# Writing out the two pair loops of a fused attention layer on every engine

### Which function is being tuned?

```python
x = x + attn_a(layernorm(x))      # causal softmax attention, B, T, D = 4, 256, 256
x = x + ffn(layernorm(x))         # per-token int8 quantization, 256 x 256 weight
x = x + attn_b(layernorm(x))      # rope, slots of 64 by cumulative logsumexp, gated output
x = x + ffn(layernorm(x))

# attn_a, for batch b and head h
logits = q @ k.T * rsqrt(128) + causal mask
out = softmax(logits) @ v, all heads, @ w_o + b_o

# attn_b
A = tril(q @ k.T * scale)
ok = enz * (A @ es); qv = softmax(ok)
o = tril((qv * enz) @ es.T) @ v
out = (rms_norm(o) * g_norm_weight * silu(g)), all heads, @ Wo.T
```

### Which lines change?

Every loop over pairs, on SyncE, GpSimd, ScalarE, VectorE and TensorE and in both attentions, becomes a Python loop. The bodies are unchanged and are emitted seven times, with the pair as a constant: addresses and semaphore values are then constants of the instructions, and there is no counter and no branch. For pair 0 the conditions `isinstance(x, int) and x == 0` in the bodies now hold, so that waits on the batch before the first are not emitted. The order of the work on every engine is the same.

```diff
--- before.py
+++ after.py
@@ -324,7 +324,7 @@
             sp.dma_start(ws2[0:RANK, :], b_ws2).then_inc(small_ld, 16)
             sp.dma_start(ws2[BIAS_ROW:BIAS_ROW + 1, :], b_bs2.rearrange("(o n) -> o n", o=1)).then_inc(small_ld, 16)
             sp.dma_start(const[:, K_TRI:K_END], consts[:, K_TRI:K_END]).then_inc(table_ld, 16)
-            with sp.Fori(1, PAIRS) as i:
+            for i in range(1, PAIRS):
                 cols = bass.ds(i * (2 * P), 2 * P)
 
                 sp.wait_ge(a.w_lo, a.splits * i)
@@ -408,7 +408,7 @@
             pool.wait_ge(bias_ld, 16 * 4)
             g.tensor_tensor(acc[:, :, :], acc[:, :, :], bo_b[:, :].unsqueeze(1).to_broadcast([P, TILES, D]), ALU.add
                             ).then_inc(a.y_acc, 1)
-            with pool.Fori(0, PAIRS - 1) as i:
+            for i in range(PAIRS - 1):
                 split_tail(a, i + 1, 0)
                 split_tail(a, i + 1, 1)
                 split_out_tail(a, i, wo)
@@ -641,7 +641,7 @@
             act.wait_ge(small_ld, 16 * 7)
             s.activation(w8b[:, :, :], w8[:, :, :].bitcast(I8), ACT.Copy).then_inc(cast_done, 1)
             s.activation(gwh[:, :], gw[:, :], ACT.Copy, scale=0.5).then_inc(gwh_done, 1)
-            with act.Fori(0, PAIRS - 1) as i:
+            for i in range(PAIRS - 1):
                 a_body(i, False)
             a_body(PAIRS - 1, True)
 
@@ -989,7 +989,7 @@
                     a_norm_step(0)
                 if f == 2:
                     tail(0, 3, 5)
-            with dve.Fori(0, PAIRS - 1) as i:
+            for i in range(PAIRS - 1):
                 a_body(i, False)
             a_body(PAIRS - 1, True)
 
@@ -1418,7 +1418,7 @@
                 a_task((j % 2, j // 2, None), j, 0, 0)
 
             pe.wait_ge(xts[0].lo, 4)
-            with pe.Fori(0, PAIRS - 1) as i:
+            for i in range(PAIRS - 1):
                 a_body(i, False)
             a_body(PAIRS - 1, True)
 
```

### What does the profiler show before the change?

How to read it: one execution, slowest core, us unless ns; L and a number is a source line. 1 busy time by engine, 2 the same in 40 slices (tenths; PEclk the granted TensorE clock), 3 DMA queues, 4 the chain that set the end, 5 groups by cost and what they waited for, 6 DMA issues and landing times.

```text
span 819.7 us, 14465 instructions
## 1 busy us (share of the span) xinstructions
PE 770.2 (94%) x4556; PEld 654.7 (80%) x4556; DVE 581.3 (71%) x1502; ACT 435.4 (53%) x1188; POOL 285.7 (35%) x291
## 2 busy tenths in 40 slices
PE   5899999999999995799999999999999999999963
PEld 4788888888888883478888888888888888888852
DVE  4555555555555558878887888798879888887686
ACT  3555565555556542465556465656564665555420
POOL 6311020201102014444536346355364463553222
PEclk9999999999999999899999999999999999999997
DMA  6110101101010100100101001001010010000001
GB/s 226 40 52 13 38 13 38 51 0 51 13 38 13 51 1 14 53 0 14 54 0 54 10 13 51 0 13 51 0 33 31 13 51 0 13 0 0 1 1 52
DMA packets 23653, 23.74 MB, mean 29 GB/s; under 512 B 2369, under 2 KB 23361, under 8 KB 23506
## 3 DMA queue, kind: packets, MB, share of 16 engines
q1 hardware_dynamic: 23634, 23.51, 9.0%
HBM read 22.45 MB, written 1.05 MB: 29 GB/s over the span
## 4 chain that ended last, share of the span: by engine, by line
PE 90%; DVE 5%; POOL 1%; ACT 1%; issue 1%; DMA 1%; SPq 0%; DVEq 0%; ACTq 0%; POOLq 0%
PE ps L1276 22%; PE ps L1483 11%; PE ps L1385 7%; PE ps L1283 5%; PE ps L1306 5%; PE ps L1349 3%; PE ps L1390 3%; PE ps L1495 3%; PE ps L1520 3%; PE ps L1325 3%; PE ps L1507 2%; PE ps L1402 2%; PE ps L1537 2%; PE ps L1539 2%; PE ps L1509 2%; PE ps L1508 2%
## 5 line engine op out<-in xcount | busy, mean ns | idle before, releaser
L1276 PE MATMUL ps<-xT_hi,w_hi 128*128 128x512 f32 x256 | 110.4, 431 | 5.3 <-DVE rot L1012 3.6
L1276 PE MATMUL ps<-xT_hi,w_lo 128*128 128x512 f32 x256 | 102.0, 399 | 0.0
L1276 PE MATMUL ps<-xT_lo,w_hi 128*128 128x512 f32 x256 | 101.5, 396 | 0.0
L1042 DVE TENSOR_TENSOR wt<-ps,const 128x384 f32<-128x384 f32 x128 | 68.2, 554 | 40.4 <-PE ps L1496 20.4
L383 POOL TENSOR_TENSOR w_lo<-w_raw,w_hi 128x512 fp32r<-128x512 f32 x32 | 40.8, 1285 | 155.8 <-ACT w_hi L535 154.1
L439 POOL TENSOR_TENSOR rot_s<-rot_s,const 128x512 f32<-128x512 f32 x64 | 82.1, 1293 | 21.1 <-ACT rot_s L678 21.1
L580 ACT ACTIVATE wt<-wt,negmax 128x128 f32<-128x128 f32 (+1 forms) x128 | 56.7, 444 | 28.2 <-DVE negmax L906 28.2
L894 DVE TENSOR_TENSOR v<-ps,bv_b 128x256 f32<-128x256 f32 x64 | 27.0, 422 | 51.9 <-PE ps L1283 51.9
L697 ACT ACTIVATE v<-ps 128x256 f32<-128x256 f32 x64 | 24.5, 382 | 72.4 <-PE ps L1483 72.2
L1276 PEld LDWEIGHTS ps<-xT_hi,w_hi 128*128 128x128 f32 x256 | 49.0, 192 | 15.1 <-issue 4.5
L1031 DVE RECIPROCAL enz<-zs 128x128 f32<-128x128 f32 x64 | 60.3, 943 | 1.0 <-ACT zs L684 1.0
(11 more groups left out here) (170 smaller groups left out, 2236.9 us busy)
## 6 DMA issues: line engine op xcount, KB each, us to landing
w_raw<-a_w_q SPq DMA_DIRECT2D x8, 256.0 KB, 2.8
w_raw<-a_w_k SPq DMA_DIRECT2D x8, 256.0 KB, 3.2
wv<-a_w_v SPq DMA_DIRECT2D x8, 256.0 KB, 3.4
wo<-a_w_o SPq DMA_DIRECT2D x8, 256.0 KB, 2.7
w_raw<-b_Wq SPq DMA_DIRECT2D x8, 256.0 KB, 2.7
w_raw<-b_Wk SPq DMA_DIRECT2D x8, 256.0 KB, 3.3
wc<-b_Wv SPq DMA_DIRECT2D x8, 256.0 KB, 3.5
wc<-b_Wg SPq DMA_DIRECT2D x8, 256.0 KB, 3.7
```

The costliest lines, as they stand in the source:

```text
L1042: d.tensor_tensor(dst, src[:, 0:384], tri3, ALU.mult).then_inc(done, 1)
L1276: ins = mm(PJ[n[0]], w[:, m, c, h * P:(h + 1) * P], x[:, c, cols], start=(t == 0), stop=(t == len(terms) - 1))
```

### How long did it take before?

| what | value |
| --- | --- |
| time, median of 3 runs | 821.5 us (821.5 to 821.55) |
| span of the profiled execution | 819.7 us |
| TensorE (PE) busy | 770.2 us, 94% of the span |
| VectorE, ScalarE, GpSimd busy | 581.3, 435.4, 285.7 us |
| chain that ended last, by engine | PE 90%, DVE 5% |
| TensorE busy from 164 to 200 us (first loop) | 36.00 of 36.00 us, granted clock 1.00 |
| TensorE busy from 551 to 606 us (second loop) | 54.92 of 55.00 us, granted clock 1.00 |
| instruction queues q8 and q14 | 10 packets, 0.16 MB; 9 packets, 0.07 MB |

### What happened to the run time?

The edit hardly moved the run time (-0.29%).

The kernel after the change takes 820.63 us against 822.36 us for the kernel before on the same chips, both medians of 20 runs. The ratio is 0.9971 with a 95% interval of 0.9959 to 0.9982. It compares the fast runs, 19 of each kernel (one run of each took 4327 us), and is not the quotient of the two medians, which is 0.9979. The ratio stands for 0.29% faster, or 2.4 us of the 821.5 us at the head of this document; the two medians differ by 1.7 us.

The account below looks back on a forecast made before the run. TensorE was taken to bound the kernel where the change acts. Gains of 1.6 us at the `ws2` products and half of 1.4 us at L1595 sum to 2.3 us, giving 819.2 us, 8 times in 10 between 817.4 and 822.5 us.

Parts of the forecast that it names:

- The first loop gives nothing.: First loop: its last pair takes the same time as the looped pairs, within 0.01 us, so no gain was expected.
- Register work and branches on the other engines are off the path: Both loops: TensorE never waits for another engine there, so only what the loop costs TensorE itself can come back.
- The products with `ws2` have 1.6 us to give, as their address comes from a register.: Second loop, groups multiplying `ws2` by a register address: 7 x 0.16 + 7 x 0.07 = 1.6 us gain.
- Half of 1.4 us at the transposes of `qp` (L1595), because part may be a wait for `qp`, which stays.: Second loop, around L1595: 0.47 us looped, 0.37 us behind it; 14 x 0.10 = 1.4 us, half counted.
- The sum of 2.3 us.: Whole kernel: gain from the `ws2` products plus half of that at the L1595 transposes, 2.3 us in all.
- Fetching the longer program stays hidden.: All engines: reading new instructions throughout costs nothing visible, as straight-line code ran at full rate in the last pairs.
- The stall of half a microsecond a pair that was feared: TensorE, 14 pairs, where weight loads share DMA engines: fetch stalls give 826.5 us; slower by over 0.2% had chance 0.20.

### Why the time was predicted well and the cause was not

**The cause.** The change made the kernel 0.29% faster (0.18% to 0.41%), because ScalarE reacts sooner to TensorE in the second attention loop, which shortens a pair there from 55.13 to 54.87 us. In the loop, ScalarE's tasks wait first for TensorE's projection and then for a second semaphore whose count comes from the loop counter. The register instruction for this count (35 ns in the trace, 43 ns at batch 0) stands behind the first wait, so it runs only once TensorE has signalled, and it delays the copy by 0.08 to 0.09 us. TensorE waits for the outcome at four places of a pair: twice for `zT`, which follows the copy of `v`, and twice for `qp`, which follows the copy of `rot_s`. Counts that are constants need no such instruction. Shown by this: with all loops kept and only the two waits of ScalarE exchanged, a pair took 54.83 us instead of 55.13 us, and the written-out kernel takes 54.87 us. The ratio of whole times was 0.9984 (0.9960 to 1.0008) for this exchange, so that it is the pair that shows the cause and not the whole time. Seven pairs of 0.26 us are 1.8 us; the timed gain is 2.4 us, with 1.5 to 3.4 us inside its interval. In the profiled execution the part behind the seventh pair took 1.6 us longer, at a mean granted clock of 0.84 where it had been 0.90, so how the timed gain of the whole kernel is made up is not fully accounted for.

The Trainium skill, in "Perfetto Trace Analysis", section "DVE / Act Engine Instruction", has an instruction of ScalarE decoded by the sequencer and pushed into a wait queue, where it waits for its semaphores. This trace agrees as far as it shows it: an `ACTIVATE` that itself waited for TensorE started 0.43 us after the last matmul's start, and one with a register instruction between took 0.52 us.

**The time.** The forecast was 819.2 us from a kernel before at 821.5 us, a gain of 2.3 us. The measured time is 820.63 us beside 822.36 us, with a ratio that stands for 2.4 us. That the two gains agree so closely is in part luck, as the next points show.

**The first loop gives nothing.** Right. It was read from the equal times of the looped pairs and the last one, and its seven pairs take 249.65 us before and 249.64 us after.

**"Register work and branches on the other engines are off the path".** Wrong, and this is the step that failed. It was drawn from a TensorE that is 94% busy, or 54.92 of 55.00 us in the loop, with no wait for others that the list of waits names there. But the busy times of the matmuls overlap, so short waits of 0.05 to 0.15 us left no idle time to list; even 0.25 us that TensorE lost at one place of the kernel after left it at 376.00 of 376.00 us busy. With TensorE alone written out a pair took 55.12 us, so nothing was gained. With all the others written out it took 54.87 us, which is all of the gain, and with ScalarE alone 54.85 us.

**The products with `ws2` have 1.6 us to give, as their address comes from a register.** These are the two stretches of a pair from the products with `ws2` (L1453) to the next products (L1520). The size was nearly right and the reason wrong. With a constant address in an otherwise unchanged kernel the two stretches stayed at 1.14 and 1.05 us. What ended them was the wait for `zT`. The last pair, used as the sample of code without a loop, is written out on every engine at once, so that its 0.98 us could not tell whose loop had cost the rest. About 0.06 us at batch 0 was TensorE's own: 1.05 us with every other engine written out, 0.99 us with TensorE too. There a register instruction of 36 ns stood between the signal for `zT` and the product, as on ScalarE.

**Half of 1.4 us at the transposes of `qp` (L1595), because part may be a wait for `qp`, which stays.** The wait was rightly seen, the conclusion that it stays was not: it is the wait itself that shrank, as `qp` came earlier. The stretch, from the matmul before to the one behind the transposes, fell from 0.47 to 0.50 us to 0.39 to 0.42 us at 14 places, 1.1 us in all.

**The sum of 2.3 us.** It comes close to the 2.4 us timed, but its terms were off in both directions. The stretches at L1453 gave 7 x 0.15 + 7 x 0.06 = 1.5 us (1.6 expected), those at L1595 gave 1.1 us (0.7 counted), and TensorE's own written-out code lost 14 x 0.045 = 0.6 us at the products of L1507, ahead of which it waits for three semaphores. The prediction did not have this. That is 2.0 us. Another 0.25 us was lost once, in the first pair, where TensorE waited for VectorE. The second loop became shorter by 1.8 us in the trace. The part behind the loop was taken as unchanged, and was 1.6 us longer in the profiled execution.

**Fetching the longer program stays hidden.** Right inside the second loop, but for at most 0.25 us in the first pair, whose cause is open. The instruction queues moved 0.84 MB in place of 0.23 MB, and the six pairs behind the first took 54.79 to 54.87 us, where the kernel with all its loops and the waits exchanged took 54.77 to 54.86 us a pair. The stall of half a microsecond a pair that was feared did not come. The Trainium skill, in "Runtime: NRT & Kernel Launch", section "Instruction fetch mechanics", says that each engine's sequencer streams its instructions ahead of time, so that long straight code costs little, and that a taken branch to a page out of the window stalls. The trace agrees on the first. On the second, removing the turn of TensorE's loop gave nothing that can be seen here: 55.12 us a pair with TensorE alone written out, 55.13 us before.

### What carries over to other kernels?

In a loop with register counts, put the wait that is released last at the end of the row of waits, so that the counts of the others are computed before the engine blocks. Here that made a pair as short as in the written-out kernel, with a change of order in two places and the body written once. An engine that reads as full can still wait a tenth of a microsecond at a time; to find such waits, compare start-to-start stretches between kernels and not the busy share. A written-out copy of a loop body in the same trace is a good sample of what writing out brings, but it does not tell which engine brings it. And a gain in a loop is not yet a gain of the kernel: look at the granted clock behind it too.

### What did the runs show of the hardware that was not expected?

Constants can also cost. Ahead of the products of L1507 TensorE waits for three semaphores (`b_es`, `b_sc`, `b_okn`). With its loop the last L1465 is followed by L1507 after 0.23 us, and written out after 0.27 us, in the kernel with TensorE alone written out as in the kernel after. The sequencer's records at L1504, before and then after:

```profile
L1504 PEldq EVENT_SEMAPHORE  x31: 51/51/3467, 364.8 to 780.2; - x31
```

```profile
L1504 PEldq EVENT_SEMAPHORE  x31: 2271/2408/3484, 364.1 to 778.1; - x31
```

The separate wait instruction lasts 51 ns in the kernel before and 2408 ns written out (both are medians). So in the written-out code it is this instruction that blocks until the last of the three comes, and the matmul follows behind it. In the loop, by the instruction stream, the wait for `b_es` sits on a register instruction and those for `b_sc` and `b_okn` come after it. The Trainium skill, in "Perfetto Trace Analysis", section "Identifying Dependency Chains", says that an instruction which waits on several engines may get such event-semaphore instructions ahead of it, and the trace agrees. That another order of the three waits would give the 0.045 us back was not tried.

The last pair of the kernel before, always written out on TensorE, has the same step: its stretch to L1507 is 755.21 - 754.93 = 0.28 us.

The written-out kernel also lost 0.25 us once, in the first pair of the second loop. VectorE idled ahead of one instruction, and TensorE then waited for VectorE:

```profile
411.06 0.42 DVE L1052 TENSOR_TENSOR ok<-ps,enz 128x256 f32<-128x256 f32 x1 [0.41 <-PE ps L1509]
...
413.05 0.30 PEld L1390 LDWEIGHTS ps<-oT_lo,wo_hi 128*128 128x128 f32 x2 [0.39 <-DVE oT_lo L922]
```

In the pair behind it VectorE's idle time before the same instruction is 0.06 us. The kernel with all but TensorE written out has the same idle time of 0.41 us and the same loss, and the one with ScalarE alone written out has neither. The trace names TensorE's L1509 as what ended VectorE's idle time, but the last matmul of L1509 had started 0.73 us before, where it is 0.38 us in the next pair. So something else held VectorE up, which no run tells; that it waited for its own instructions cannot be excluded. The sum of 2.0 us above less these 0.25 us is 1.7 us, near the 1.8 us of the trace.
